# Attention stage of a graph network: another walk, ring, order and division of work between the engines

## Chip, cores and metric

The kernel runs on one core of a Trainium2 chip. The metric is the device time of one execution in microseconds (us), lower is better. Before the change it took 4044.43 us, the median of 3 runs (4043.84 to 4046.24).

## What is computed

Two graph layers over 6250 nodes of 256 features and 100000 edges sorted by destination. The first (messages from edge features, a sum per node, a three-layer network with normalizations) is untouched. The second is the attention stage that the change rewrites:

```
Wh = (x @ W.T).reshape(n, 4, 64)
e = leaky_relu(einsum(Wh[src], att[:, :64]) + einsum(Wh[dst], att[:, 64:]), 0.2)   # [edge, head]
e_max = segment_max(e, dst);  e_exp = exp(e - e_max[dst]);  denom = segment_sum(e_exp, dst)
agg = segment_sum(e_exp / (denom[dst] + 1e-16) * Wh[src], dst)
x = layernorm(x + elu(agg))
```

## The kernel before

128 edges make an edge tile (782 in all), 128 nodes a node tile (49). `attention` takes the edges in groups of `GROUP` = 5 tiles (640 edges); a group belongs to one node tile, and a node tile takes as many groups as its edges need. With the given destinations there are 185 groups. The maximum of a node is a running one: each group raises it where needed, and the sums so far are multiplied by `shrink` = exp(old maximum - new).

For a group p each engine runs its own program, `part(p)`, written out by hand for `AHEAD` = 4 groups in a loop body, with three groups ahead of the loop. The engines meet at semaphores, one per step and slot p % 4. The steps:

- SyncE, `load` (L1084 to L1095): the source indices `idx` and the run marks `breaks` of a group, two DMAs, when `scanned(p - 4)` is set.
- GpSimd, `gather` (L1110 to L1120): five indirect DMAs fetch the 640 rows of `wh_table` (4 heads of 64 values and a score) into slot p % 4. It waits for `half_mm(p - 4)` ahead of the first and `att_mm(p - 4)` ahead of the fourth.
- VectorE `hit(p)` (L1303, L1308): the 0/1 matrix edge x node of each tile, made one group ahead. After it `walk.advance()`.
- PE `turn_scores` (L1214) turns the scores; VectorE `scan` (L1318) takes the maximum of each run of edges with one destination; PE `turn_runs` (L1220) turns it back; VectorE `mask` (L1324, L1330) keeps the last edge of a run.
- ScalarE `high` (L1144) and VectorE `rest` (L1336) split it into two parts for exact fp32r products; PE `node_tops` (L1233, L1235) carries it to the nodes; VectorE `tops_of_nodes` (L1344 to L1355) forms the new maximum `node_z`, the difference `fall`, and writes `z_max`.
- ScalarE `high_z` (L1180) and VectorE `low_z` (L1387) split `node_z`, ScalarE `scores` (L1173) adds the node scores; PE `turn_hits` (L1227) and ScalarE `hit` (L1162) give the turned 0/1 matrix; PE `nodes` (L1246) carries maximum and score from nodes to edges.
- VectorE `exponents` (L1359 to L1366): score, leaky relu, minus maximum, clamp at 0. ScalarE `weights` (L1148): exponential. ScalarE `weigh` (L1156) multiplies three heads of five tiles, fifteen instructions, VectorE `weigh` (L1371) the fourth head.
- PE `add_up` (L1257): the sum per node, two passes for each tile, tiles 0 to 2 (`half_mm`) and 3 to 4 (`att_mm`). VectorE `accumulate` (L1379, L1382) adds it to `sum1`, three groups later.

Order within `part(p)`: VectorE scan(p), accumulate(p-3), mask(p), exponents(p-1), rest(p), weigh(p-1), tops_of_nodes(p), hit(p+1), low_z(p). ScalarE high(p), scores(p), weights(p-1), nine weighings of p-1, hit(p), high_z(p), shrinks(p), six weighings of p-1. PE turn_runs(p), add_up(p-2) tiles 3 to 4, turn_hits(p), node_tops(p), turn_scores(p+1), add_up(p-1) tiles 0 to 2, nodes(p).

`Visits` is the walk over (tile, node, group left) in registers of each engine; behind the last group of a node tile (49 times) it loads the next node's entries from `plan` in memory (L145 to L151), up to four loads. `Rounds` holds the trips of the loop. `run_prep` (from L1423) prepares marks and codes ahead of the stage. What stands behind `attention` is unchanged.

Of the kernel before, what the change touches and what calls it, by code (L numbers as in the profile page):

```python
# [21 lines left out]
P = 128  # L22
# [6 lines left out]
UNIT = 2  # L29
AHEAD = 4  # L30
GROUP = 5

# [9 lines left out]
NO_NODE = 3.0e6  # L42
DIV_GROUP = float(65536 // GROUP + 1)
# [8 lines left out]
NEXT_ROW, WRAP_ROW = 5, 6  # L52
# [68 lines left out]
class Visits:  # L121
# [4 lines left out]
    def __init__(self, eng, plan, name):  # L126
        self.eng, self.plan = eng, plan
        self.tile, self.node, self.chunk, self.left, self.more = [
            eng.alloc_register(f"{name}_{n}") for n in ("tile", "node", "chunk", "left", "more")]
        eng.reg_mov(self.node, 0)  # L130
        eng.reg_mov(self.chunk, 0)
        eng.reg_load(self.tile, plan[0:1, 0, 0:1])
        eng.reg_load(self.left, plan[0:1, COUNT_ROW[GROUP], 0:1])

# [5 lines left out]
    def advance(self):  # L140
        eng = self.eng
        eng.reg_add(self.tile, self.tile, GROUP)
        eng.reg_add(self.left, self.left, -1)
        with eng.If_eq(self.left, 0):
            node = eng.snap(self.node, min_val=0, max_val=NODE_TILES - 1)  # L145
            eng.reg_load(self.more, self.plan[0:1, WRAP_ROW, bass.ds(node, 1)])
            eng.reg_add(self.chunk, self.chunk, self.more)
            eng.reg_load(self.node, self.plan[0:1, NEXT_ROW, bass.ds(node, 1)])
            node = eng.snap(self.node, min_val=0, max_val=NODE_TILES - 1)
            eng.reg_load(self.tile, self.plan[0:1, 0, bass.ds(node, 1)])  # L150
            eng.reg_load(self.left, self.plan[0:1, COUNT_ROW[GROUP], bass.ds(node, 1)])  # L151


class Rounds:
# [4 lines left out]
    def __init__(self, eng, plan, name, size=UNIT):  # L159
        self.eng, self.name, self.size = eng, name, size  # L160
        self.reg = eng.alloc_register(f"{name}_round")
        eng.reg_mov(self.reg, 1)
        self.trips = eng.value_load(plan[0:1, COUNT_ROW[size] + 1, 0:1], min_val=1, max_val=MANY)
        self.now = [1, 2, 3]
# [8 lines left out]
    def seen(self, sems, at, k=None):  # L173
        sem = sems[at % AHEAD] if k is None else sems[self.size * (at % AHEAD) + k]
        self.eng.wait_ge(sem, self.now[1 + at // AHEAD])

    def landed(self, sems, at, k=None):

        sem = sems[at % AHEAD] if k is None else sems[self.size * (at % AHEAD) + k]
        self.eng.wait_ge(sem, self.now[at // AHEAD] * 16)  # L180


def bass_gnn_resnorm(nc, x, srcT, dstT, dst_rows, eaT, eps, ee_w1, ee_b1, ee_w2, ee_b2, w1, b1, g1T,
                     be1T, w2, b2, g2T, be2T, w3, b3, bn_g, bn_b, gat_wT, att_src, att_dst, out):
    with ExitStack() as ctx:
# [21 lines left out]
        plan = sb("plan", [1, 7, NODE_TILES + 1], I32)  # L207
# [797 lines left out]
def attention(nc, env):  # L1005
# [6 lines left out]
    BY_ACT = HEADS - 1  # L1012
# [4 lines left out]
    chunk_base = take(sums, at, [P + 1])  # L1017
    run_max = take(sums, at, [2, P])

    with ExitStack() as own:  # L1020
        score_parts = own.enter_context(nc.sbuf_tensor("score_parts", [P, NODE_TILES + 1, 2, HEADS], F32R))
        run_prep(nc, e, last_cols, chunk_base, score_parts, [at[0]])

        def many(name, n=AHEAD):
            return [phase_sem(f"{name}{i}") for i in range(n)]

        def ps(name, shape, dt=F32):
            return own.enter_context(nc.psum_tensor(name, shape, dt))

        rows = take(sums, at, [AHEAD * GROUP * TABLE])  # L1030
        rows_by_slot = rows.rearrange("p (t c) -> p t c", c=TABLE)
        whg = rows_by_slot.rearrange("p t (h c) -> p t h c", h=HEADS)
        breaks = take(sums, at, [AHEAD, P])
# [5 lines left out]
        fall, shrink = take(sums, at, [AHEAD, HEADS]), take(sums, at, [AHEAD, HEADS])  # L1039
        ze, zp = take(sums, at, [GROUP, HEADS]), take(sums, at, [2 * GROUP, HEADS])  # L1040
        edge_z = take(sums, at, [GROUP, 2, HEADS])
# [4 lines left out]
        hits_r = own.enter_context(nc.sbuf_tensor("hits_r", [P, AHEAD * GROUP, P], F32R))  # L1046
# [9 lines left out]
        presence = own.enter_context(nc.sbuf_tensor("presence", [P, GROUP, TOP_WIDE], F32R))  # L1056
        idx = [own.enter_context(nc.sbuf_tensor(f"gidx{u}", [P, GROUP], I32)) for u in range(AHEAD)]
# [8 lines left out]
        whg_in = many("whg_in", AHEAD * GROUP)  # L1066
        (idx_in, breaks_in, hits_set, turned, hitsT_set, scores_turned, scanned, runs_turned, masked_set, high_set,
         tops_set, top_mm, node_set, node_high, node_low, score_in, fall_set, shrink_set, node_mm, zp_set, p_set, dve_weighed, act_half, act_weighed,
         half_mm, att_mm, att_out) = [many(n) for n in (
            "g_idx g_breaks g_hits g_turned g_hitsT g_scores g_scanned g_runs g_masked g_high g_tops g_topmm g_node g_nodehigh g_nodelow g_scorein "  # L1070
            "g_fall g_shrink g_nodemm g_zp g_p g_dweighed g_ahalf g_aweighed g_halfmm g_attmm g_attout").split()]
# [4 lines left out]
        def slot(p, n=AHEAD):  # L1076
# [4 lines left out]
        def _(sp):  # L1081
            rounds, walk = Rounds(sp, plan, "lists", GROUP), Visits(sp, plan, "lists")

            def load(p):  # L1084
                u = p % AHEAD
                tile, _, _ = walk.place()
                row = sp.snap(tile * HEADS, min_val=0, max_val=HEADS * (ALL_TILES - GROUP))
                if p >= AHEAD:
                    rounds.seen(scores_turned, p - AHEAD)
                    rounds.seen(scanned, p - AHEAD)  # L1090
                    sp.sem_inc(lists_free, 1)
                sp.dma_start(idx[u][:, :], e["srcT"][:, bass.ds(tile, GROUP)]).then_inc(idx_in[u], 16)
                sp.dma_start(breaks[0:HG, u, :], e["breaks_dram"][bass.ds(row, HG), :]).then_inc(
                    breaks_in[u], 16)
                walk.advance()  # L1095

            for p in range(AHEAD):
                load(p)
            with sp.Fori(0, rounds.trips):
                rounds.begin()  # L1100
                for u in range(AHEAD):
                    load(u + AHEAD)
# [3 lines left out]
        def _(pool):  # L1106
            g = nc.gpsimd
            rounds = Rounds(pool, plan, "whg", GROUP)

            def gather(p):  # L1110
                u = p % AHEAD
                rounds.landed(idx_in, p)
                for k in range(GROUP):
                    if p >= AHEAD and k in (0, HALF):
                        rounds.seen(att_mm if k else half_mm, p - AHEAD)
                    if k in (0, HALF):
                        pool.sem_inc(gather_free, 1)
                    g.indirect_dma_start(rows_by_slot[:, GROUP * u + k, :], None,  # L1118
                                         e["table"], bass.IndirectOffsetOnAxis(ap=idx[u][:, k:k + 1], axis=0)
                                         ).then_inc(whg_in[GROUP * u + k], 16)  # L1120

            for p in range(AHEAD):
                gather(p)
            with pool.Fori(0, rounds.trips):
                rounds.begin()
                for u in range(AHEAD):
                    gather(u + AHEAD)
                rounds.end()

            for s in breaks_in + whg_in:  # L1130
                pool.wait_ge(s, pool.snap(rounds.trips * 16) + 16)

        @block.scalar
        def _(act):
            a = nc.scalar
            for s in high_set + p_set + act_half + act_weighed + hitsT_set + shrink_set + node_high + score_in:
                act.sem_inc(s, 1)
            rounds, walk = Rounds(act, plan, "weigh", GROUP), Visits(act, plan, "weigh")
            act.wait_ge(consts_set, 1)

            def high(p):
                rounds.seen(masked_set, p)
                rounds.seen(top_mm, p - 2)
                a.activation(tops[:, p % 2, :, 0, :], masked, ACT.Copy).then_inc(high_set[p % AHEAD], 1)  # L1144

            def weights(p):
                rounds.seen(zp_set, p)
                a.activation(whg[:, slot(p), :, C:GROW].rearrange("p k h c -> p k (h c)"),  # L1148
                             zp[:, slot(p, 2), :], ACT.Exp).then_inc(p_set[p % AHEAD], 1)

            def weigh(p, first, behind, done):
                rounds.seen(p_set, p)
                for k in range(first, behind):
                    for h in range(BY_ACT):
                        row = whg[:, GROUP * (p % AHEAD) + k, h, :]
                        ins = a.activation(row[:, 0:C], row[:, 0:C], ACT.Copy, scale=row[:, C:GROW])  # L1156
                ins.then_inc(done[p % AHEAD], 1)
# [540 lines left out]
```

## Time and profile before

| | |
|---|---|
| median of 3 runs | 4044.43 us |
| profiled execution, its own time | 4045.77 us |
| its span | 4044.0 us |
| mean granted TensorE clock | 0.951 |
| busy in the span | PE 84%, VectorE 62%, ScalarE 46%, GpSimd 54% |
| attention stage | about 2476 to 3937 us |

```profile
PE   5999999999979999999999984777777777777760
DVE  6666666666644555555555545767766666666666
ACT  3333333333323333333333332767766666666663
POOL 6888888888852222222222214766666666666652
PEclk9999999999989999999999996999999999989995
```

Each digit is one fortieth of the span, in tenths of busy time (for PEclk of the full clock); the attention stage is the last sixteen but one. DVE is VectorE, ACT is ScalarE, POOL is GpSimd, SP is SyncE. A row of the profile names the line, the engine, what is written and read, and how often; a bracket gives the idle time ahead of it and what ended it. "issue" means that nothing in the profile ended it.

### The profile page before, as it was taken

What the parts mean: (1) busy time and instruction counts of PE and PEld (TensorE: products, weight loads), DVE (VectorE), ACT (ScalarE), POOL (GpSimd) and SP (SyncE); (2) the same over time, 40 slices, a digit from 0 to 9 for tenths busy, and PEclk for the clock granted to TensorE, in tenths of its full rate; (3) what the DMA queues carried; (4) which work ended last, traced back from release to release, by engine and by line L of the source; (5) the groups of instructions that cost most, each with busy time, mean ns of one, the idle gap of its engine ahead of it and who ended that gap; (6) DMA issues with size and microseconds to landing.
All of it is one profiled execution on the core that took longest, in us unless ns stands there. A gap on an engine that the chain in (4) does not pass through costs nothing. (4 is left out here: it accounts for less than half of the span.)

```text
span 4044.0 us, 79506 instructions
## 1 busy us (share of the span) xinstructions
PE 3384.0 (84%) x14943; PEld 2369.0 (59%) x14943; DVE 2499.5 (62%) x8557; ACT 1865.3 (46%) x5954; POOL 2176.7 (54%) x3145
## 2 busy tenths in 40 slices
PE   5999999999979999999999984777777777777760
PEld 4777777777755555555555553555555555555550
DVE  6666666666644555555555545767766666666666
ACT  3333333333323333333333332767766666666663
POOL 6888888888852222222222214766666666666652
PEclk9999999999989999999999996999999999989995
DMA  6555555555530000000000002333333333333333
GB/s 195 150 152 151 151 151 152 149 150 150 151 90 14 23 21 22 22 21 21 21 21 21 21 20 75 99 90 93 94 90 88 90 88 90 86 85 87 86 89 115
DMA packets 240812, 352.27 MB, mean 87 GB/s; under 512 B 77138, under 2 KB 180308, under 8 KB 240788
## 3 DMA queue, kind: packets, MB, share of 16 engines
q0 software_dynamic: 87648, 241.42, 21.4%
q1 hardware_dynamic: 153140, 110.60, 10.0%
q14 instruction: 18, 0.15, 0.0%
q8 instruction: 6, 0.10, 0.0%
HBM read 330.61 MB, written 21.20 MB: 87 GB/s over the span
## 5 line engine op out<-in xcount | busy, mean ns | idle before, releaser
L1118 POOL DMA_INDIRECT sums<-wh_table,gidx x960 | 934.1, 973 | 537.5 <-issue 505.5
L486 POOL DMA_INDIRECT arena<-in_x,idx x866 | 842.8, 973 | 203.6 <-issue 197.1
L1257 PE MATMUL ps_att<-sums,hits_r 128*128 128x260 f32 x1896 | 568.3, 433 | 258.6 <-ACT sums L1156 258.6
L1156 ACT ACTIVATE sums<-sums 128x64 f32<-128x64 f32 x2850 | 719.8, 336 | 6.2
L797 PE MATMUL ps<-w2s,arena 128*128 128x512 f32 x1568 | 690.8, 593 | 3.0 <-ACT arena L869 3.0
L521 ACT ACTIVATE arena<-ps_hid 128x512 f32<-128x512 f32 x433 | 259.1, 598 | 736.3 <-PE ps_hid L548 616.7
L563 PE MATMUL ps_sum<-arena 128*128 128x256 f32 x1728 | 567.7, 410 | 36.1 <-DMA arena<-in_x,idx 20.4
L645 POOL TENSOR_TENSOR arena<-arena,powers 128x1 f32<-128x1 f32 (+1 forms) x203 | 42.0, 207 | 1028.8 <-DVE arena L934 832.7
L1257 PEld LDWEIGHTS ps_att<-sums,hits_r 128*128 128x128 f32 x1896 | 353.8, 203 | 344.5 <-ACT sums L1156 295.7
L565 PE MATMUL ps_sum<-arena 128*128 128x258 f32 x1728 | 518.0, 382 | 0.0
L619 DVE TENSOR_TENSOR sums<-sums,ps_sum 128x512 f32 x432 | 297.3, 688 | 333.4 <-PE ps_sum L565 328.9
L797 PEld LDWEIGHTS ps<-w2s,arena 128*128 128x128 f32 x1568 | 294.7, 190 | 335.4 <-issue 329.2
L563 PEld LDWEIGHTS ps_sum<-arena 128*128 128x128 f32 x1728 | 265.3, 188 | 186.9 <-DMA arena<-in_x,idx 124.9
L565 PEld LDWEIGHTS ps_sum<-arena 128*128 128x128 f32 x1728 | 328.7, 190 | 45.2
L926 DVE TENSOR_TENSOR arena<-ps,b_all 128x1024 f32<-128x1024 f32 x98 | 120.2, 1226 | 379.1 <-PE ps L797 379.1
L546 PE MATMUL ps_hid<-ee_whl,ea_high 128*128 128x256 f32 x866 | 298.9, 367 | 55.0 <-DVE ea_low L585 40.9
L1246 PE MATMUL ps_node<-node_parts,hits_turned 128*128 128x256 f32 x955 | 192.4, 338 | 108.5 <-DVE node_parts L1387 108.0
L1246 PEld LDWEIGHTS ps_node<-node_parts,hits_turned 128*128 128x128 f32 x955 | 149.9, 219 | 181.2 <-DVE node_parts L1387 176.7
L869 ACT ACTIVATE arena<-ps_n,be1s,g1s 128x128 f32<-128x128 f32 x392 | 142.3, 470 | 195.3 <-PE ps_n L792 195.3
L601 DVE TENSOR_SCALAR arena<-iota_row,arena 128x128 f32<-128x128 f32 x866 | 214.1, 289 | 16.7
L548 PE MATMUL ps_hid<-ee_whb,ea_low 128*128 128x256 f32 x866 | 222.9, 280 | 0.0
L546 PEld LDWEIGHTS ps_hid<-ee_whl,ea_high 128*128 128x128 f32 x866 | 163.8, 189 | 85.7 <-issue 73.2
(201 smaller groups left out, 5319.8 us busy)
## 6 DMA issues: line engine op xcount, KB each, us to landing
arena<-in_eaT SPq DMA_DIRECT2D x868, 64.0 KB
sums<-wh_table,gidx POOLq DMA_INDIRECT x960, 2.8
arena<-in_x,idx POOLq DMA_INDIRECT x866
arena<-in_x SPq DMA_DIRECT2D x98, 128.0 KB, 2.3
wh_table<-arena SPq DMA_DIRECT2D x49, 130.0 KB
x_rows<-arena SPq DMA_DIRECT2D x49, 128.0 KB
sums<-x_rows SPq DMA_DIRECT2D x7, 896.0 KB, 6.9
out_rows<-sums SPq DMA_DIRECT2D x7, 896.0 KB, 4.9
```

Source lines behind the costliest of these rows:

```text
L486: g.indirect_dma_start(xg[:, UNIT * (p % AHEAD) + k, :], None, x, bass.IndirectOffsetOnAxis(ap=idx[p % AHEAD][:, k:k + 1], axis=0)).then_i ...
L521: nc.scalar.activation(hid[:, p % 2, :, 0:EMB], ps_hid[p % 2][:, :, :], ACT.Relu).then_inc(hid_set[p % AHEAD], 1)
L546: nc.tensor.matmul(ps_hid[p % 2][:, k, :], ea_high[:, p % 2, tile], ee_whl[:, :], start=True, stop=False)
L548: mm = nc.tensor.matmul(ps_hid[p % 2][:, k, :], ea_low[:, p % 2, tile], ee_whb[:, :], start=False, stop=True)
L563: nc.tensor.matmul(ps_sum[u % 2][:, 0, 0:D], hits[:, u, k, :], xg[:, UNIT * u + k, :], start=(k == 0), stop=(k == UNIT - 1))
L565: mm = nc.tensor.matmul(ps_sum[u % 2][:, 1, 0:EMB + 2], hits[:, u, k, :], hid[:, u % 2, k, :], start=(k == 0), stop=(k == UNIT - 1))
L619: v.tensor_tensor(to[:, 0:D + EMB].rearrange("p (a f) -> p a f", a=2), to[:, 0:D + EMB].rearrange("p (a f) -> p a f", a=2), ps_sum[u % 2][ ...
L797: mm = t_.matmul(to, rowsT[:, k, :], weights[:, k, :], start=(k == 0), stop=(k == n - 1))
L1118: g.indirect_dma_start(rows_by_slot[:, GROUP * u + k, :], None, e["table"], bass.IndirectOffsetOnAxis(ap=idx[u][:, k:k + 1], axis=0)).then ...
L1156: ins = a.activation(row[:, 0:C], row[:, 0:C], ACT.Copy, scale=row[:, C:GROW])
L1246: mm = t.matmul(ps_node[:, NODE * k:NODE * k + NODE_WIDE], hitsT[:, GROUP * (p % 2) + k, :], node_parts[:, p % 2, :], start=True, stop=True)
L1257: mm = t.matmul(ps_sum[p % 2][:, :, :], hits[:, at, :], whg[:, at, :, :], start=(k == 0), stop=(k == GROUP - 1))
```

## The change

- The ring has `RING` = 6 slots for rows, marks, 0/1 matrices and lists, and the loop bodies hold six groups; waits reach back six groups.
- The walk keeps tile, groups left and a mark of the last node in one packed word: one load and four quotients and remainders by 1024.
- VectorE's order is scan(p), low_z(p-1), accumulate(p-3), mask(p), exponents(p-1), rest(p), hit(p+1), weigh(p-1), tops_of_nodes(p).
- ScalarE clamps (Relu of maximum - score, then Exp with scale -1) and writes the running maximum (`keep_z`). Its order is high(p), weights(p-1), six weighings, scores(p), hit(p), nine weighings, high_z(p), shrinks(p), keep_z(p), walk.
- PE's order is turn_runs(p), nodes(p-1), add_up(p-2) tiles 0 to 2, node_tops(p), turn_hits(p), turn_scores(p+1), add_up(p-2) tiles 3 to 4.
- GpSimd waits once a group, for both lists of the slot, which SyncE loads when `att_mm(p - 6)` is set.
- `score_parts` moves into `sums`; `run_prep` fills the words and is followed by an `end_phase`.

The core of the diff:

```diff
 class Visits
+    def unpack(self):
+        eng = self.eng
+        eng.reg_mod(self.tile, self.word, FIELD)
+        eng.reg_div(self.last, self.word, FIELD)
+        eng.reg_mod(self.left, self.last, FIELD)
+        eng.reg_div(self.last, self.last, FIELD)
...
         with eng.If_eq(self.left, 0):
+            eng.reg_add(self.chunk, self.chunk, self.last)
+            eng.reg_mul(self.last, self.last, NODE_TILES)
+            eng.reg_add(self.node, self.node, 1)
+            eng.reg_sub(self.node, self.node, self.last)
             node = eng.snap(self.node, min_val=0, max_val=NODE_TILES - 1)
-            eng.reg_load(self.more, self.plan[0:1, WRAP_ROW, bass.ds(node, 1)])
-            eng.reg_add(self.chunk, self.chunk, self.more)
-            eng.reg_load(self.node, self.plan[0:1, NEXT_ROW, bass.ds(node, 1)])
-            node = eng.snap(self.node, min_val=0, max_val=NODE_TILES - 1)
-            eng.reg_load(self.tile, self.plan[0:1, 0, bass.ds(node, 1)])
-            eng.reg_load(self.left, self.plan[0:1, COUNT_ROW[GROUP], bass.ds(node, 1)])
+            eng.reg_load(self.word, self.plan[0:1, WORD_ROW, bass.ds(node, 1)])
+            self.unpack()
...
         run_prep(nc, e, last_cols, chunk_base, score_parts, presence, [at[0]])
+        e["end_phase"]()
...
 SyncE, load(p)
-                if p >= AHEAD:
-                    rounds.seen(scores_turned, p - AHEAD)
-                    rounds.seen(scanned, p - AHEAD)
+                if p >= RING:
+                    rounds.seen(att_mm, p - RING)
 GpSimd, gather(p)
-                rounds.landed(idx_in, p)
+                rounds.landed(lists_in, p, each=2)
+                pool.sem_inc(gather_free, 1)
                 for k in range(GROUP):
-                    if p >= AHEAD and k in (0, HALF):
-                        rounds.seen(att_mm if k else half_mm, p - AHEAD)
...
 ScalarE
             def weights(p):
+                rounds.seen(over_set, p)
+                a.activation(zp, over, ACT.Relu).then_inc(zp_set[p % RING], 1)
                 rounds.seen(zp_set, p)
+                a.activation(whg[:, slot(p), :, C:GROW].rearrange("p k h c -> p k (h c)"), zp, ACT.Exp,
+                             scale=-1.0).then_inc(p_set[p % RING], 1)
...
+            def keep_z(p):
+                _, node, _ = walk.place()
+                rounds.seen(fall_set, p)
+                a.activation(e["z_max"][:, bass.ds(node, 1), :].rearrange("p o h -> p (o h)"), node_z[:, p % 2, :],
+                             ACT.Copy).then_inc(z_set[p % RING], 1)
                 walk.advance()
...
             def part(p):
                 high(p)
-                scores(p)
                 if p >= 1:
                     weights(p - 1)
-                    weigh(p - 1, 0, HALF, act_half)
+                    weigh(p - 1, 0, FIRST)
+                scores(p)
                 hit(p)
+                if p >= 1:
+                    weigh(p - 1, FIRST, GROUP)
                 high_z(p)
                 shrinks(p)
-                if p >= 1:
-                    weigh(p - 1, HALF, GROUP, act_weighed)
+                keep_z(p)
...
 PE
             def part(p):
                 turn_runs(p)
+                if p >= 1:
+                    nodes(p - 1)
                 if p >= 2:
-                    add_up(p - 2, HALF, GROUP, act_weighed, att_mm)
+                    add_up(p - 2, 0, HALF)
+                node_tops(p)
                 turn_hits(p)
-                node_tops(p)
                 turn_scores(p + 1)
-                if p >= 1:
-                    add_up(p - 1, 0, HALF, act_half, half_mm)
-                nodes(p)
+                if p >= 2:
+                    add_up(p - 2, HALF, GROUP)
...
 VectorE, tops_of_nodes(p)
-                v.tensor_tensor(node_z[:, q, :], z, zt, ALU.max).then_inc(node_set[s], 1)
+                rounds.seen(z_set, p - 1)
+                chain.step(v.tensor_tensor(node_z[:, q, :], z, zt, ALU.max))
+                rounds.seen(shrink_set, p - RING)
                 v.tensor_tensor(fall[:, s, :], z, node_z[:, q, :], ALU.subtract).then_inc(fall_set[s], 1)
-                rounds.seen(fall_set, p)
-                chain.step(v.tensor_tensor(z, z, node_z[:, q, :], ALU.max))
 VectorE, exponents(p)
-                chain.step(v.tensor_tensor(ze, ze, edge_z[:, :, 0, :], ALU.subtract))
-                rounds.seen(p_set, p - 2)
-                v.tensor_scalar(zp[:, slot(p, 2), :], ze, 0.0, None, ALU.min).then_inc(zp_set[p % AHEAD], 1)
+                rounds.seen(zp_set, p - 1)
+                v.tensor_tensor(over, edge_z[:, :, 0, :], ze, ALU.subtract).then_inc(over_set[p % RING], 1)
 VectorE, part(p)
                 scan(p)
+                if p >= 1:
+                    low_z(p - 1)
                 if p >= 3:
                     accumulate(p - 3)
                 mask(p)
                 if p >= 1:
                     exponents(p - 1)
                 rest(p)
+                hit(p + 1)
                 if p >= 1:
                     weigh(p - 1)
                 tops_of_nodes(p)
-                hit(p + 1)
-                low_z(p)
```

## Rows read from the trace of the kernel before

**Rows 1.** The instructions of L1318: count, duration in ns, first and last start.
```profile
L1318 DVE TENSOR_TENSOR_SCAN sums<-sums,ps_scores x191: 401/403/411, 2488.3 to 3928.0; 20x128 f32<-20x128 f32 x191
```
**Rows 2.** Timeline of VectorE: start us, duration us, instruction; the first and last of 18 scans.
```profile
2511.47 0.41 DVE L1318 TENSOR_TENSOR_SCAN sums<-sums,ps_scores 20x128 f32<-20x128 f32 x1
...
2628.87 0.40 DVE L1318 TENSOR_TENSOR_SCAN sums<-sums,ps_scores 20x128 f32<-20x128 f32 x1
```
**Rows 3.** Windows: us; busy of PE, PEld, DVE, ACT, POOL; PE clock, DMA share, GB/s.
```profile
2488.00:3936.00 1448.00, 1066.26 (x5526) 810.42 (x5525) 989.65 (x4190) 970.26 (x3995) 926.93 (x954) 0.93 0.34 90
2520.00:2628.00 108.00, 81.09 (x455) 60.83 (x454) 80.32 (x344) 79.92 (x331) 75.51 (x80) 1.00 0.38 98
```
**Rows 4.** Waits of the attention stage: us in total, times, longest.
```profile
ACT tops L1144 <- DVE sums L1330: 346.7, 191, 21.0
...
DVE sums L1344 <- PE ps_top L1235: 68.6, 164, 1.9
DVE node_parts L1387 <- issue: 63.8, 49, 1.4
DVE sums L1371 <- ACT sums L1148: 50.8, 180, 0.5
DVE sums L1330 <- PE ps_runs L1220: 44.7, 46, 1.7
```
**Rows 5.** Timeline of one part without a node boundary, all engines.
```profile
2562.34 0.24 ACT L1148 ACTIVATE sums<-sums 128x20 f32<-128x20 f32 x1 [0.66 <-DVE sums L1366]
...
2562.61 2.26 ACT L1156 ACTIVATE sums<-sums 128x64 f32<-128x64 f32 x9
...
2564.78 0.68 ACT L1162 ACTIVATE hits_turned<-ps_hits 128x640 fp32r<-128x640 bf16 x1
...
2564.93 1.59 PE L1257 MATMUL ps_att<-sums,hits_r 128*128 128x260 f32 x6 [1.39 <-ACT sums L1156]
...
2565.36 0.19 ACT L1180 ACTIVATE node_parts<-sums 128x4 fp32r<-128x4 f32 x1
...
2565.55 1.53 ACT L1156 ACTIVATE sums<-sums 128x64 f32<-128x64 f32 x6
2565.81 0.83 DVE L1308 TENSOR_TENSOR hits_r<-iota_row,sums 128x640 fp32r<-128x640 f32 x1
2566.55 0.15 DVE L1387 TENSOR_TENSOR node_parts<-sums,node_parts 128x4 fp32r<-128x4 f32 x1
...
2566.76 0.86 PE L1246 MATMUL ps_node<-node_parts,hits_turned 128*128 128x256 f32 x5 [0.25 <-DVE node_parts L1387]
...
2568.16 0.23 DVE L1359 TENSOR_REDUCE sums<-ps_node 128x40 f32<-128x80 f32 x1
...
2568.86 0.18 DVE L1364 TENSOR_TENSOR sums<-sums 128x20 f32<-128x20 f32 x1
```
**Rows 6.** Register instructions of VectorE's queue in the walk: count, duration min/median/max ns.
```profile
L146 DVEq TENSOR_LOAD <-plan x49: 299/304/321, 2644.6 to 3883.3; - x49
...
L147 DVEq FUSED_REGOPS  x49: 74/74/74, 2645.0 to 3883.7; - x49
```
**Rows 7.** A window as in group 3, and PE's timeline in it.
```profile
3021.00:3022.00 1.00, 1.00 (x6) 0.85 (x5) 0.97 (x5) 0.71 (x3) 0.00 (x0) 0.50 0.11 42
...
3021.15 1.43 PE L1246 MATMUL ps_node<-node_parts,hits_turned 128*128 128x256 f32 x5
```
**Rows 8.** GpSimd's timeline, the first two gathers of a group.
```profile
2560.42 0.95 POOL L1118 DMA_INDIRECT sums<-wh_table,gidx  x1 [0.89 <-issue]
2561.67 0.95 POOL L1118 DMA_INDIRECT sums<-wh_table,gidx  x1 [0.30 <-issue]
```
**Rows 9.** SyncE's timeline at the end of the node phase.
```profile
2447.33 0.33 SPq L748 DMA_DIRECT2D wh_table<-arena  x1
...
2450.43 0.34 SPq L1448 DMA_DIRECT2D sums<-in_dst_rows  x1
```

## What the change does to the time, predicted

> **What bounds the kernel now.** I read the busy time by slice first: the change touches only the attention stage, which runs over the last third of the span. Every group of five edge tiles has one scan on VectorE (L1318), 191 of them from 2488.3 to 3928.0 us [rows 1]: 1439.7 us for 190 periods, 7.58 us each. In that stage no engine is full: PE is busy 1066 of 1448 us, VectorE 990, ScalarE 970, GpSimd 927 [rows 3]. So waits and order set the period, not throughput.
>
> Next I read the scans in order of time: before the first node boundary they stand (2628.87 - 2511.47) / 17 = 6.91 us apart [rows 2], at a granted clock of 1.00 [rows 3]. Then the waits of the stage [rows 4] and one plain part [rows 5]. VectorE is the engine that hardly waits: 68.6 us / 164 = 0.42 before L1344, 50.8 / 180 = 0.28 before L1371. ScalarE waits 346.7 / 191 = 1.8 us for L1330 and 0.66 us for L1366; PE waits 1.39 us for ScalarE. VectorE's own order is therefore the bound of a plain part. 190 x 6.91 = 1313 us; 127 us remain. Of these 63.8 us are 49 waits of "issue" before L1387 [rows 4]: VectorE walks to the next node with four loads of 0.30 us (L146, L148, L150, L151; one stands in the rows) and register operations of up to 0.07 us between them [rows 6], 1.4 us more than the compare before it covers, and L1387 is queued behind them. Another 44.7 us are 46 waits of L1330 for PE [rows 4]. [...] The other 18 us are the start of the pipeline and small waits.
>
> **What goes.** (a) Parts. The destinations give 185 groups of five tiles; a trip holds 4 parts before and 6 after, so ceil(185/4) x 4 + 3 = 191 scans become ceil(185/6) x 6 + 3 = 189. Two periods less, 188 instead of 190.
> (b) The walk. Four loads become one (-0.9 us on VectorE), and four quotients and remainders come in. The trace has no division; a bound below is the 0.07 us of a fused register operation, above the 0.30 us of a load [rows 6]. I take 0.1 each, since they are register work; the walk then costs about 0.9 us, at worst 1.9. On VectorE it stands behind `hit`, whose compare runs 0.83 us [rows 5], so 0.1 to 1.1 us come out.
> (c) VectorE loses L1366 and L1355 (about 0.2 us each start to start, like L1364, 0.18 [rows 5]); the hit behind `rest` also fills the waits for the exponential and for L1344. On its own VectorE would need about 6.0 us: 6.91 - 0.4 - 0.4 - 0.2.
> (d) GpSimd: one gather follows the other in 1.25 us, five in 6.28 us, and 0.58 us more at the head of a group while it waits for PE [rows 8]. With six slots this wait goes. 6.3 us a group is its floor.
>
> **What comes: a chain over ScalarE.** This is where I differ from a plain sum of savings. `high_z(p)` used to stand ahead of the last six weighings; now it stands behind all fifteen. `low_z(p)`, `nodes(p)`, `exponents(p)` and the next exponential all hang on it, and the exponential opens the next fifteen weighings. One turn, from the times of [rows 5]:
> - exponential to first weighing: 2562.34 to 2562.61, 0.27
> - six weighings: 1.53 less the overlap of 0.09, 1.44
> - `scores`: about 0.15 (L1180 and L1167, on smaller tiles, take 2565.36 to 2565.55 together, 0.1 each)
> - `hit`: 2564.78 to 2565.36, 0.58
> - nine weighings: 2562.61 to 2564.78, 2.17
> - `high_z` 0.19 and 0.04 to its reader (as 2562.34 + 0.24 to the next start at 2562.61): 0.23
> - `low_z` to the first matmul of `nodes`: 2566.55 to 2566.76, 0.21
> - `nodes`: 0.86 and 0.03 to the reader, 0.89
> - reduce to the subtraction: 2568.16 to 2568.86, 0.70; the subtraction itself 0.18 and 0.03 to ScalarE, 0.21
> - the new clamp on ScalarE: 0.24 like L1148 on the same 128x20, and 0.03 for its own semaphore, 0.27
>
> Sum 7.12 us; I take 7.15. Before, the piece from the exponential to `high_z` was 3.02 us (2562.34 to 2565.36), now 4.61. VectorE meanwhile waits more than a microsecond before `low_z`, which stands ahead of `accumulate`, the masks and `exponents`. From `low_z` to the reduce VectorE itself needs some 1.1 us (accumulate, two masks), the same as PE's 0.21 + 0.89, so neither adds. PE's other branch, nodes, first three products, tops, turned hits, reaches ScalarE's `hit` about 0.4 us early at full clock: `nodes` ends 1.25 us ahead of the exponential, the first three products take 1.4, tops 0.8 and the turning 0.5 (durations like those of L1257 and L1246, less overlap), which makes 1.45 us behind the exponential, and `hit` is due 0.27 + 1.44 + 0.15 = 1.86 behind it.
>
> **What hides what.** At a boundary ScalarE walks after `keep_z`, where it would wait 1.2 us and more for the mask; VectorE's 0.1 to 1.1 us fall into its wait before `low_z`. So the 63.8 us go nearly whole, unless a division costs much more than a load. The clamp and `keep_z` are not free: the clamp is in the sum; `keep_z` (0.19) lies in ScalarE's wait. The running maximum on ScalarE is asked for only in the next part, more than 4 us later. SP loads the lists after `att_mm(p-6)`, later in the slot's life than the scan, but a part and more ahead of the gather.
> [...] With the clamp left on VectorE the chain would hold 0.21 instead of 0.27, 11 us over 188 parts.
>
> **Outside the loop.** A new `end_phase` after `run_prep`: between the last store of the node phase and the first load of the next stand 3.1 us, landing included [rows 9]; 0 to 3 us, I take 2, since the store's landing is most of it. The preparation gets some eight small VectorE instructions of 0.15 to 0.25 us and the first gather waits for the second list, issued 0.6 us later: 2 us. Together +4.
>
> **Sum.** 188 x 7.15 = 1344 us against 1439.7: -96. For PE's clock I add 20 stretches at the lower level at 1.2 us, +24: the 46 of now mostly follow boundaries, whose long waits go, but in each new part PE stands idle some 0.7 and 1.2 us with only `turn_runs` between, so it won't be none. -96 + 24 + 4 = -68. The profiled execution took 4045.8 us (span 4044.0), 1.3 above the median 4044.4: 4045.8 - 68 = 3978, less 1.3, **3976 us**. With none of these stretches 3952; with twice the number 4000. Division at its upper bound makes ScalarE's walk 1.9 us against a cover of some 1.6: 49 x 0.3, 15 more. The likeliest case's own range is 3935 to 4015.
>
> **Rivals.**
> 1. *PE's clock falls in almost every part* (slower than before). PE's work stays about 1066 / 191 = 5.6 busy us a part, the period is longer than a plain one now, and the idle stretches lie ahead of `nodes`, which is on the chain. Where the clock is 0.50, `nodes` costs 0.6 us more on the chain, and the six passes of the first three products 1.1 more on the branch that had 0.4 us to spare. Together 1.0 to 1.5 us a part: 188 x 8.3 = 1560, 4044.4 + 121 + 4 = 4169 us; it decides from 7.64 us a part, that is an average of 0.5 us lost in each. For it: the 46 stretches now. Against: the 17 plain parts up to 2628 us ran at clock 1.00 with a wait of 1.39 us in each [rows 3, 5]. Chance 0.14.
> 2. *The chain is shorter than I think, VectorE and GpSimd decide.* Then 6.3 us a part, GpSimd's floor: 188 x 6.35 = 1194, -246 + 4, 3803 us. For it: both engines are relieved, ScalarE is busy only 970 of 1448 us. Against: `high_z` is in order behind fifteen weighings on one engine, and nothing bypasses them. 0.10.
> 3. *The division costs far more than a load* or the change saves the walk only on paper: 1 us each, walks of 4.5 us, 2 to 3 us uncovered at 49 boundaries on two engines: 49 x 2.5 = +122, 4098 us; 0.04. A gain and loss that cancel (7.6 us a part) within 0.2%, 8 us: 0.03, which is also about what a measurement tells from no change.
>
> **Chances.** Forecast 0.69, rivals 0.14, 0.10, 0.07. Faster 0.80, same 0.03, slower 0.17. The range is 3870 to 4060: below it lies most of rival 2, above it most of rival 1.
>
> **What would show it.** Right: scans 7.1 to 7.2 us apart in the stretch before the first boundary, so slower there than the 6.91 of now, and the same period at boundaries; VectorE's largest wait is before `low_z` on ScalarE's `high_z`; ScalarE's largest are for the mask and the subtraction; no wait of "issue" near 1.4 us; GpSimd waits for lists or slots, not PE in each group. Wrong: scans 6.3 us apart and GpSimd without a wait (rival 2); PE's granted clock under 0.8 over the stage with `nodes` at 1.4 us (rival 1); a gap of over 1 us behind the walk's division (rival 3).

## The result: slower by 1.8%, and the profile after

The changed kernel takes 4116.7 us (median of 4 runs, 4111.9 to 4122.2) against 4044.2 (4043.8 to 4046.2) for the kernel before on the same chip: ratio 1.0179, 95% interval 1.0161 to 1.0196. The prediction, 3976 us and faster, missed in size by 141 us and in sign; the time lies above its range.

The profiled execution has a span of 4114.6 us. The instructions of the scan (L1334, the L1318 of [rows 1]) and of VectorE's loop branch; columns as in that group:
```profile
L1334 DVE TENSOR_TENSOR_SCAN sums<-sums,ps_scores x189: 402/409/411, 2487.6 to 3990.3; 20x128 f32<-20x128 f32 x189
...
L1427 DVEq COMPARE_BRANCH  x31: 56/63/69, 2554.2 to 3997.5; - x31
```
189 scans as forecast, but 1502.7 / 188 = 7.99 us apart, where 7.15 plus the clock's share had been said. By their place in the trip of six the mean distances are 7.41, 7.67, **11.02**, 7.37, 6.82 and 7.70 us. One part in six takes 3 to 4 us more than the rest. The stage's waits show on which engine (us in total, times, longest), those of VectorE first:
```profile
DVE node_parts L1399 <- ACT node_parts L1190: 225.6, 157, 1.7
DVE sums L1334 <- issue: 99.0, 31, 3.8
DVE sums L1360 <- PE ps_top L1252: 49.5, 76, 1.3
DVE sums L1372 <- PE ps_node L1262: 31.4, 52, 1.2
DVE sums L1383 <- issue: 20.1, 49, 0.4
...
PEld ps_runs L1237 <- DVE sums L1334: 350.6, 189, 5.1
POOL sums L1125 <- DMA sums<-run_breaks: 312.5, 129, 5.2
ACT tops L1153 <- DVE sums L1346: 294.3, 189, 23.0
ACT hits_turned L1174 <- PE ps_hits L1244: 55.7, 87, 2.4
```
The first row is the predicted chain: VectorE's largest wait is before `low_z`. The second is new and stands in no step of the prediction: 31 waits of 3.2 us for nothing that the profile shows, one a trip, called the stop from here on. The timeline of VectorE and TensorE (start us, duration us) around the first of them:
```profile
2553.88 0.17 DVE L1366 TENSOR_TENSOR sums<-z_max,sums 128x4 f32<-128x4 f32 x1
2554.08 0.16 DVE L1368 TENSOR_TENSOR sums<-z_max,sums 128x4 f32<-128x4 f32 x1
2557.62 0.41 DVE L1334 TENSOR_TENSOR_SCAN sums<-sums,ps_scores 20x128 f32<-20x128 f32 x1 [3.38 <-issue]
...
2552.49 1.04 PE L1273 MATMUL ps_att<-sums,hits_r 128*128 128x260 f32 x4
2558.08 0.61 PE L1237 MATMUL ps_runs<-ident,sums 20*128 20x20 f32 x2 [4.54 <-DVE sums L1334]
2558.62 1.44 PE L1262 MATMUL ps_node<-node_parts,hits_turned 128*128 128x256 f32 x5
2559.86 2.80 PE L1273 MATMUL ps_att<-sums,hits_r 128*128 128x260 f32 x6
```
The loop branch stands at 2554.2 us, and the scan behind it, whose input was ready long before, starts at 2557.62. TensorE waits 4.54 us for it and then works at the lower clock. Windows of the kernel after, as [rows 3]:
```profile
2486.00:3998.00 1512.00, 1041.63 (x5457) 839.35 (x5457) 920.02 (x3768) 1014.23 (x4322) 939.97 (x954) 0.88 0.33 86
...
2552.00:2554.00 2.00, 1.54 (x13) 1.07 (x12) 1.67 (x7) 2.00 (x9) 1.70 (x2) 1.00 0.30 77
2554.00:2558.00 4.00, 0.00 (x0) 0.00 (x0) 0.59 (x4) 2.35 (x12) 2.40 (x3) 0.99 0.46 117
2558.00:2566.00 8.00, 7.62 (x29) 6.46 (x29) 4.62 (x21) 3.73 (x15) 4.94 (x5) 0.58 0.35 95
```
The granted clock over the stage is 0.88 against 0.93 of [rows 3]. What the 3.2 us may be, the list of DMA queues hints at (packets, MB, share of the engines), first for the kernel after:
```profile
q14 instruction: 170, 1.39, 0.1%
```
and for the kernel before:
```profile
q14 instruction: 18, 0.15, 0.0%
```
152 more packets of instructions, 4.9 for each of 31 trips, of 1.39 MB / 170 = 8.2 KB each. So I read the stop as VectorE's loop being loaded anew in every trip. That reading was the theory of the experiments: the change lengthened VectorE's loop from four parts to six (354 instructions as built). Its rivals: the stop belongs to the order of work; or the slower period is the lower clock alone (the prediction's rival 1).

### The profile page after: what moved, and what is told of

Read it like the earlier page. It is cut to its first block and busy times, and to the rows that moved or that the text cites. A ratio compares the mean times of both kernels' runs of the same rounds, so it can differ in the third digit from the quotient of the medians.

```text
span 4114.6 us, 78211 instructions
## 1 busy us (share of the span) xinstructions
PE 3350.7 (81%) x14874; PEld 2401.3 (58%) x14874; DVE 2429.6 (59%) x8140; ACT 1910.1 (46%) x6289; POOL 2183.7 (53%) x3141
## 3 DMA queue, kind: packets, MB, share of 16 engines
q14 instruction: 170, 1.39, 0.1%
## 5 line engine op out<-in xcount | busy, mean ns | idle before, releaser
L1125 POOL DMA_INDIRECT sums<-wh_table,gidx x960 | 947.1, 987 | 598.7 <-DMA sums<-run_breaks 337.4
L1273 PEld LDWEIGHTS ps_att<-sums,hits_r 128*128 128x128 f32 x1870 | 391.5, 227 | 53.6
L1237 PE MATMUL ps_runs<-ident,sums 20*128 20x20 f32 x378 | 77.3, 280 | 273.7 <-DVE sums L1334 273.5
L1237 PEld LDWEIGHTS ps_runs<-ident,sums 20*128 20x128 f32 x378 | 58.0, 191 | 350.6 <-DVE sums L1334 350.6
```

The lines of the kernel that those rows point to most:

```text
L1273: mm = t.matmul(ps_sum[p % 2][:, :, :], hits[:, at, :], whg[:, at, :, :], start=(k == 0), stop=(k == GROUP - 1))
```

## Experiments

Each ratio is to the kernel before on the same chip, with its 95% interval; a time without a ratio is that of a single execution. Where memsets are added, nothing else is computed differently.

### Moving VectorE's code: 110 and 50 memsets

```diff
+            for one in spare[:110]:      # [:50] in the second
+                v.memset(one, 0.0)
             v.memset(tops_all[:, :, GROUP * TOP:].bitcast(F32), 0.0)
```
The one-column memsets stand ahead of VectorE's loop and shift its code.

> The changed kernel with 110 one-column memsets on VectorE ahead of its attention loop (each about 60 ns, some 6 us at a point where VectorE waits for the first gather). Nothing in the loop differs; only where its 354 VectorE instructions (numbers 677 to 1030 of that engine's program) lie: now 787 to 1140. Theory (code loading): the 31 waits of 'issue' of 3 to 3.8 us before L1334 (scan), one at each trip's branch, come from VectorE's code being loaded again, since the loop lies over one block of code more than can be held; 152 more packets on the instruction queue than before the change speak for it. Moved so that it lies over two blocks, the stall goes: 31 x 3.3 = 100 us, and with it a part of the half-clock stretches that follow it, 20 to 60 us: 3960 to 4010 us, the instruction queue back to about 18 to 25 packets. [...] Rival (trip bookkeeping: registers, the counting of semaphores or the longer reach of the waits costs 3.3 us a trip): nothing changes but 0 to 6 us more, 4117 to 4123. Rival (PE's clock alone is the loss): also 4117.

Measured 4103.3 us, ratio 1.0159 (1.0133 to 1.0185), 171 instruction packets: the stop stayed, and the expectation that it would go with this shift missed. That the shifted loop lies over two blocks was an assumption of mine; no run shows it.

> The same with 50 memsets: the loop is VectorE instructions 727 to 1080. [...] If only some other effect of added instructions (a later start, another phase of the clock) helped the kernel with 110, this one should gain about half of what that gains.

Measured 4026.5 us, a single time: 90 us less than the changed kernel, by 50 instructions that do nothing. Half of what 110 brought, 13.4 / 2 = 7 us, missed as a forecast. Its DMA queues:
```profile
q14 instruction: 20, 0.16, 0.0%
```
and the stage's waits:
```profile
DVE node_parts L1399 <- ACT node_parts L1190: 264.7, 187, 1.7
DVE sums L1383 <- issue: 19.3, 49, 0.4
DVE sums L1334 <- issue: 17.2, 31, 0.7
ACT hits_turned L1174 <- PE ps_hits L1244: 44.1, 80, 2.4
```
The 31 waits before the scan fall from 99.0 to 17.2 us and the packets from 170 to 20. Timed again:

> The changed kernel with 50 one-column memsets ahead of VectorE's attention loop, its single look (4026.5 us) now timed in rounds. If the placement of the code alone is worth some 90 us of the change's 4117: 4020 to 4032 us, ratio to before 0.996 to 0.999. If the look was chance: near 4117. Scans stay near 7.5 us apart by either, since nothing in the order is changed.

Measured 4028.0 us (4026.5 to 4029.9), ratio 0.9968 (0.9955 to 0.9980). So the place of the code costs the change 4116.7 - 4028.0 = 89 us (85 by the two ratios), 82 of them in the waits before the scan, and without that it is 0.3% faster than before.

### A shorter ring

```diff
-RING = 6
+RING = 5
```
In this kernel the buffers of two, taken by the parity of the group, don't alternate from the last part of a trip to the first of the next; groups there share a buffer, and its sums are not the reference's. The instructions and waits are those of a ring of five.

> [...] Code loading: no stall at the branch, as in the kernel before. The gather of p is now released by att_mm(p-5), one part later in its slot's life: after it a list load of about 2.6 us, five gathers of 6.3 us and 2.8 us of landing, 12 us, against about 11 until turn_scores(p): GpSimd may set the pace by up to 1 us a part. So 3960 to 4010 us if the ring of five suffices, up to 4180 if it doesn't; the bookkeeping rival: 37 stalls of 3.3 us remain, 4130 us or more.

Measured 4017.7 us (4013.2 to 4019.5), ratio 0.9937 (0.9913 to 0.9962), 8 us above the range expected, with 19 packets and no stop. A loop that was made shorter (296 instructions as built, 37 trips) has no stop at this place either, and the rival of the trip's bookkeeping, 37 stops and 4130 us, is out.

### Which places are bad

The same edit with other counts.

> The changed kernel with 80 memsets ahead of VectorE's loop. With none and with 110 the stop behind the loop branch is there, with 50 it is not. [...]

> The changed kernel with 306 memsets (50 and 256) ahead of VectorE's loop, some 256 x 0.06 = 15 us of them more work than with 50. [...]

> The changed kernel with 178 memsets (50 and 128) ahead of VectorE's loop, some 8 us more work than with 50. [...] Rival (blocks of 128, or any place but two unlucky ones is good): no stop, 4036 us.

> The changed kernel with 128 memsets ahead of VectorE's loop. So far the stop behind the loop branch is there with 0 and 110 and absent with 50, 80, 178 and 306, and the packets of the instruction queue carry 1.39 MB / 170 = 8.2 KB each. [...] Rival (period 256 or none, and 0 and 110 are two unlucky places): no stop, 4030 us, as at 80 and 178 on either side.

> The changed kernel with 22 memsets ahead of VectorE's loop, which narrows where the bad places end between 0 and 50. [...] Either 4028 us without the stop (bad width under 18 + 22 = 40) or 4117 us with it (more than 40). A value between would speak against a stop that is there in every trip or in none.

| memsets ahead of the loop | modulo 128 | us | instruction packets | stops |
|---|---|---|---|---|
| 0 (the change) | 0 | 4116.7 | 170 | 31 |
| 128 | 0 | 4117.4 | 171 | 31 |
| 22 | 22 | 4101.8 | 170 | 31 |
| 50, 306, 178 | 50 | 4028.0, 4029.7, 4025.8 | 20, 22, 21 | none |
| 80 | 80 | 4026.9 | 21 | none |
| 110 | 110 | 4103.3 | 171 | 31 |

178 was the useful count: I had expected the stop there, it has none, and it lies 128 from 50. Everything then fits a period of 128, and a period of 256 is out: one stretch of bad places in 256 can't hold 0, 110 and 128 and leave out 80 and 178. The 22 and 110 are 13 to 15 us faster than 0 and 128; TensorE stands at the lower clock for less time there (328 and 310 us against 353 and 355), and why was not tested. The row that decides, of the run with 128 memsets, between two good places:
```profile
q14 instruction: 171, 1.40, 0.1%
```
Two views of these runs show the block itself. VectorE's memsets in the kernel with 306 of them:
```profile
2474.44 1.64 DVE L1423 MEMSET sums<- 128x1 f32 x57 [7.38 <-issue]
2476.41 3.63 DVE L1423 MEMSET sums<- 128x1 f32 x128 [0.33 <-issue]
2480.36 3.43 DVE L1423 MEMSET sums<- 128x1 f32 x121 [0.32 <-issue]
```
It pauses behind the 57th and, 128 memsets on, behind the 185th; with 80, 110, 128 and 178 it pauses behind the 57th alone. I read a pause as the edge of a block of 128 instructions, the period of the table; a packet of 8.2 KB would then hold 64 bytes for each (an estimate: 8.2 KB / 128). The second view is the instruction queue in one trip of the changed kernel, from 2653.1 to 2700.5 us:
```profile
q14 instruction: 5, 0.04, 0.4%
```
The five packets start 1.0, 3.5, 10.4, 25.2 and 44.1 us behind the branch. From the branch to the scan, 2653.1 to 2656.1 us, the same query shows the first alone:
```profile
q14 instruction: 1, 0.01, 1.3%
```
Read in the same way, the first trip has six packets and each later one up to the last branch five; the kernel with 50 memsets has none in its trips from 2600 us on. In the 30 trips up to the last branch the first packet starts 1.0 to 1.7 us behind the branch, and the scan 2.05 to 2.37 us behind that packet, late where it is late: the stop is the wait for the first. The other four cost VectorE no such wait: its longest wait of "issue" in the rest of this trip is 0.51 us.

The last three packets of the trip are 14.8 and 18.9 us apart, by this reading one block of instructions each, so the 44.3 us from the scan to the next branch are some 335 instructions (an estimate: 44.3 / 16.9 x 128), near the 354 as built. Five packets in each of 31 trips are 155, where 152 more were counted. 354 instructions in a row touch three blocks of 128 at 31 places of 128 and four at 97, and the bad stretch is at least 41 places (110 to 128 + 22) and at most 97 (81 to 128 + 49). So the stop could come with the fourth block; how many blocks stay loaded, and why a trip has five packets, no run shows.

### The walk alone

The kernel before with `Visits` of the changed kernel and the lines of `run_prep` that pack the word; ring and order as they were.
```diff
-            eng.reg_load(self.more, self.plan[0:1, WRAP_ROW, bass.ds(node, 1)])
...
-            eng.reg_load(self.left, self.plan[0:1, COUNT_ROW[GROUP], bass.ds(node, 1)])
+            eng.reg_load(self.word, self.plan[0:1, WORD_ROW, bass.ds(node, 1)])
+            self.unpack()
```

> The kernel before with the packed word's walk alone (one load, four quotients and remainders, in place of four loads), ring of four and order untouched. Theory: a walk on VectorE falls from about 2.1 us to 1.1 us, the 49 waits of 1.3 us before the line behind it go down to some 0.3 us: 49 x 1.0 = 49 us, and a part of the 46 waits for a PE at the lower clock (44.7 us) with them: 3970 to 3995 us, ratio 0.983 to 0.989. Rival (a boundary's time is set by PE's clock, which falls there anyway): under 25 us, 4015 to 4035.

Measured 3981.3 us (3978.3 to 3985.7), ratio 0.9855 (0.9838 to 0.9871): 61 us gained, inside what was expected. Its waits, which answer to the last and third-last rows of [rows 4]:
```profile
DVE node_parts L1395 <- issue: 27.7, 49, 0.6
DVE sums L1338 <- PE ps_runs L1228: 27.4, 25, 1.7
```
63.8 us became 27.7, and 44.7 us behind a slow TensorE became 27.4. So the walk is the gain of this change, and its other parts together, with the code in a good place, lose 4028 - 3981 = 47 us of it.

### Work for TensorE where it idles

```diff
+            def keep_busy(n):
+                for _ in range(n):
+                    t.transpose(ps_fill[:, :], ident_bf[:, :], ident_bf[:, :])
             def part(p):
                 turn_runs(p)
+                keep_busy(4)
...
                     add_up(p - 2, HALF, GROUP)
+                keep_busy(8)
```


> The changed kernel with 50 memsets ahead of VectorE's loop (4028 us), plus idle work for TensorE: eight 128x128 bf16 transposes into a bank of their own at the end of each part, where it waits 1.2 us for the scan, and four between turn_runs and nodes, where it waits 0.7 us. They compute nothing that is used. In 4028 us some 80 of the 188 parts run partly at the lower clock (0.50) and take 8.0 us against 7.15 at full clock. Theory (idle stretches of TensorE pull its clock down, and that costs what is left between 4028 and the forecast of 3976): the stretches at 0.50 become few, periods 7.2 us nearly everywhere, 3965 to 3985 us. Rival (the clock falls for a reason other than idle time, or the added work delays the chain as much as it gains): 4015 us or more.

Measured 3989.0 us (3987.7 to 3990.8), ratio 0.9883 (0.9867 to 0.9900): 39 us less, by transposes that nobody reads. The stage's window with them:
```profile
2486.00:3870.00 1384.00, 1081.52 (x7701) 881.05 (x7702) 910.06 (x3758) 1004.89 (x4311) 940.23 (x949) 0.96 0.36 93
```
and without them (50 memsets):
```profile
2486.00:3910.00 1424.00, 1009.05 (x5449) 809.89 (x5448) 917.60 (x3762) 1013.96 (x4325) 934.29 (x951) 0.90 0.35 91
```
The clock rises from 0.90 to 0.96. Read in windows of half a microsecond from 2510 us to the stage's last scan, TensorE was at 0.50 for 265 us in 78 stretches without the filling and 96 us in 28 with it (the kernel before: 184 us in 45; after: 353 in 90; the walk alone: 82 in 22). That the idle time brings the clock down is shown by this; the 3965 to 3985 expected was just missed, since 28 parts still run slow and the others take 7.24 us.

### The place of `high_z`

```diff
                 if p >= 1:
-                    weigh(p - 1, FIRST, GROUP)
+                    weigh(p - 1, FIRST, 3)
                 high_z(p)
                 shrinks(p)
+                if p >= 1:
+                    weigh(p - 1, 3, GROUP)
                 keep_z(p)
```
Six of the fifteen weighings now stand behind it.

> As the first (110 memsets), and high_z(p) and shrinks(p) on ScalarE moved ahead of the last six weighings (they stood behind all fifteen), keep_z(p) stays last. Chain theory: the path exponential, weighings, high_z, low_z, nodes, exponents, exponential loses six weighings, 1.44 us; VectorE, which waits 1.4 us before low_z in the changed kernel, and PE become next, at 6.3 to 6.6 us a plain part instead of 6.7 to 7.1. That is 0.4 to 0.7 us x 189 = 75 to 130 us below the kernel with 110 memsets alone, 3850 to 3920 us. Rival (PE's clock or its branch over the turned hits sets the part, not high_z): within 20 us of the first kernel.

Measured, with 110 memsets and so with the stop, 3891.2 us, ratio 0.9632 (0.9608 to 0.9657): 212 us less than 4103.3, where 75 to 130 less had been expected.

> The changed kernel with two edits: 50 one-column memsets ahead of VectorE's attention loop, and high_z and shrinks asked for ahead of the last six weighings instead of behind all fifteen. With 110 such memsets the same order gave 3891.2 us and still had the 3.0 to 3.8 us stop behind VectorE's loop branch in all 31 trips. Theory (the stop hangs on where VectorE's code lies, and is lost time in each trip): with 50 the stop is gone, 31 x 3.0 = 93 us less, 3800 us, up to 20 us less again for the clock stretches that follow the stop: 3780 to 3805. Rival (GpSimd's 6.3 us a group is the bound once the chain is short, so the stop was partly hidden by queued gathers): the gain is under 50 us, 3840 to 3885.

Measured, in a good place, 3841.3 us (3832.2 to 3843.7), ratio 0.9507 (0.9491 to 0.9523). The waits of its stage:
```profile
PE ps_scores L1233 <- DMA sums<-wh_table,gidx: 161.3, 113, 21.9
...
DVE node_parts L1401 <- ACT node_parts L1190: 5.7, 27, 0.3
```
The wait before `low_z`, 264.7 us, is 5.7: the chain over ScalarE was what bound the parts. In its place TensorE waits for gathered rows, the prediction's rival 2: scans stand 1219.0 / 188 = 6.48 us apart, 0.2 from GpSimd's 6.28 of [rows 8]. The stop is worth 50 us here and not 89, since gathers go on during it (with 110 memsets, in the stop from 2663.3 to 2666.6 us, GpSimd starts them 1.25 us apart); the rival of that expectation held.

> The kernel of 3841 us (50 memsets, high_z ahead of the last nine weighings) plus four 128x128 bf16 transposes at the end of each part of TensorE, which compute nothing that is used. There the gathers land late (TensorE waits 161 us for them) and parts at the lower clock take 7.4 us against 6.1. Theory (idle time brings the clock down): fewer stretches at 0.50, 53 slow parts become some 6.4 us: 3790 to 3825 us. Rival (GpSimd's 6.3 us a group decides in the long run, so a slower part is caught up from its queue): within 10 us of 3841.

Measured 3831.2 us (3829.9 to 3833.3), ratio 0.9494 (0.9478 to 0.9510), as the rival had it. It is 10 us less at best, as the intervals of the ratios overlap: filling TensorE brings next to nothing here. GpSimd's own bound, 6.28 x 188 = 1181 us, would be some 35 us below the 1215 us between the first and the last scan. This is the best version found, 5.1% under the kernel before.

### The clamp

```diff
-                a.activation(zp, over, ACT.Relu).then_inc(zp_set[p % RING], 1)
...
+                v.tensor_scalar(zp, over, 0.0, None, ALU.max).then_inc(zp_set[p % RING], 1)
```


> The changed kernel with 50 memsets ahead of VectorE's loop (4028 us) and the clamp before the exponential back on VectorE (a tensor_scalar maximum with zero in place of ScalarE's relu). The prediction put the clamp at 0.27 us on the chain on ScalarE and 0.21 on VectorE: 188 x 0.06 = 11 us less, 4010 to 4022 us. Rival (VectorE has become the tighter engine, what it does late delays its scan and masks): 4030 to 4045 us. The loop grows by six instructions and some waits, which may move it to a bad place: then the stop would be in the trace, and the comparison void.

Measured 4022.8 us (4021.2 to 4024.0), ratio 0.9945 (0.9928 to 0.9962) against 0.9968 with the clamp on ScalarE: (0.9968 - 0.9945) x 4042 = 9 us. The intervals of the two ratios overlap a little, so the sign is likely and the size isn't settled; its middle is near the 11 us of the prediction, and its sign is the same.

## Why the prediction was wrong, step by step

**The step that failed.** "188 x 7.15" took every part to cost what the instructions in it cost, and the prediction's section on what lies outside the chain has no term for the loading of VectorE's code, which was put at nothing. That is 89 us, and it alone turned the sign: 4117 to 4028. Without it the time would have been in the range, but faster than before by 0.3% and not by the 1.7% forecast. Nothing in the rows of before could show it: that loop had no such stop, only 18 packets. The sign was the length of the loop, four parts to six, which I didn't weigh.

**The chain, term by term.** One turn in the kernel with 50 memsets, at clock 1.00:
```profile
2569.07 0.24 ACT L1159 ACTIVATE sums<-sums 128x20 f32<-128x20 f32 x1
2569.34 1.54 ACT L1167 ACTIVATE sums<-sums 128x64 f32<-128x64 f32 x6
2570.79 0.19 ACT L1185 ACTIVATE node_parts<-sums 128x8 fp32r x1
2570.89 0.68 ACT L1174 ACTIVATE hits_turned<-ps_hits 128x640 fp32r<-128x640 bf16 x1
2571.47 2.24 ACT L1167 ACTIVATE sums<-sums 128x64 f32<-128x64 f32 x9
2573.62 0.19 ACT L1190 ACTIVATE node_parts<-sums 128x4 fp32r<-128x4 f32 x1
2573.84 0.16 DVE L1399 TENSOR_TENSOR node_parts<-sums,node_parts 128x4 fp32r<-128x4 f32 x1 [1.46 <-ACT node_parts L1190]
2574.06 0.87 PE L1262 MATMUL ps_node<-node_parts,hits_turned 128*128 128x256 f32 x5 [1.23 <-DVE node_parts L1399]
2575.09 0.23 DVE L1372 TENSOR_REDUCE sums<-ps_node 128x40 f32<-128x80 f32 x1
2575.80 0.18 DVE L1378 TENSOR_TENSOR sums<-sums 128x20 f32<-128x20 f32 x1
2576.01 0.22 ACT L1157 ACTIVATE sums<-sums 128x20 f32<-128x20 f32 x1 [0.58 <-DVE sums L1378]
2576.26 0.24 ACT L1159 ACTIVATE sums<-sums 128x20 f32<-128x20 f32 x1
```
From exponential to exponential 7.19 us, against a sum of 7.12, so this part of the prediction held. In order: 0.27 (0.27 predicted), 1.45 (1.44), 0.10 (0.15), 0.58 (0.58), 2.15 (2.17), 0.22 (0.23), 0.22 (0.21), `nodes` to the reduce 1.03 (0.89), 0.71 (0.70), 0.21 (0.21), 0.25 (0.27). The one that differs is `nodes` to the reduce: VectorE is still at the masks (L1340 and L1346), 0.14 later than TensorE. Sorting the 182 periods of this kernel from 2515 to 3900 us by what the clock and the walk did in them, the 77 at full clock without a boundary last 7.15 us on the mean.

**The clock's term was too small.** I forecast 20 stretches at 1.2 us, 24 us. The 46 waits that the forecast starts from are those of L1330 in [rows 4]; the trace of before has 39 of them at least partly in a stretch at 0.50, as near 3021 us, where `nodes` takes 1.43 us [rows 7] and not 0.86. In the same sorting 58 periods with the clock mostly at 0.50 last 7.96 us and 20 partly so 8.22: 58 x 0.81 + 20 x 1.07 = 68 us. The mechanism was the one I priced as rival 1, in four parts of ten instead of in nearly all, and filling TensorE gave back 39 us of it. The price of 1.2 us was near; the count, made from the 17 plain parts of [rows 3] although I had said that idle stretches would come to each part, wasn't.

**The sum with the sizes measured:** 3976 + (68 - 24) = 4020, and 89 for the stop: 4109, against 4117. Most of the 8 left is the walk: full-clock parts with a boundary last 7.36, 0.21 more, 49 x 0.21 = 10 us; I had let the chain hide all of it.

**The walk.** A quotient or remainder takes less than I took; the register instructions of the kernel after:
```profile
L141 DVEq ALU_OP  x50: 50/59/59, 2480.2 to 3957.8; - x50
...
L155 DVEq FUSED_REGOPS  x49: 234/241/248, 2660.0 to 3957.0; - x49
L160 DVEq TENSOR_LOAD <-plan x49: 306/315/325, 2660.3 to 3957.4; - x49
```
0.05 to 0.06 us each, not 0.1, though the fused arithmetic before the load takes 0.24. Rival 3 is out. The 63.8 us of [rows 4] went down to 20.1, "nearly whole" only in part.

**Parts, lists, GpSimd.** 189 scans, as said. GpSimd waits for the lists and not for TensorE, as said, 312.5 us in 129 waits: harmless, as it must wait somewhere when the chain is longer than its 6.3 us. The 0.17 for slower stood on the clock and the division, and the stop was in no rival.

**Weighing the change.** I took the chain 7.15 against an average of 7.58. The fair comparison was with the walk mended and nothing else: that has 7.24 us on average (1374.9 / 190), and the new order brings its chain above what VectorE's own order needed before.

## What to carry to other kernels

When a change lengthens a loop on one engine (a deeper ring, more unrolling), look in the list of DMA queues for packets of instructions that grow with the trips (18 to 170 here), and for a wait of "issue" behind the loop branch (31 of 3.2 us). Instructions added ahead of the loop then tell whether the code's place is the cause, but take several counts: here 22 and 110 left the stop as it was, and 50 and 80 removed it. Price a change of several parts against each part alone; here one part was worth -61 us and the rest took most of it back. Where an engine has long in-order work, an instruction at its end that others wait for belongs ahead of the part that nobody waits for (212 us here with the stop, 187 without).

## What the runs showed of the hardware

- The instruction queue moves packets of 8.2 KB (1.39 MB / 170); VectorE's loop of six parts stood still for 3.0 to 3.8 us in each trip at places 0, 22, 110 and 128, with 170 or 171 packets, and at 50, 80, 178 and 306 it did not, with 20 to 22. In the changed kernel (place 0) the scan started 2.05 to 2.37 us behind the first packet of the trip; behind the four later packets of the trip from 2653.1 us VectorE's longest wait of "issue" was 0.51 us.
- Added work that is of no use made the kernel faster twice: 50 memsets by 89 us, and twelve transposes a part by 39.
- After 4.54 us without a matmul TensorE's next instructions ran at a granted clock of 0.50, from 2558.0 to 2564.5 us: `nodes` took 1.44 us against 0.87.
